# ScalarE builds the diagonals of the early units one by one, and VectorE's and TensorE's orders in an early unit change

**Profile.** How to read it: one execution, slowest core, us unless ns; L and a number is a source line. 1 busy time by engine, 2 the same in 40 slices (tenths; PEclk the granted TensorE clock), 3 DMA queues, 4 the chain that set the end, 5 groups by cost and what they waited for, 6 DMA issues and landing times.

```text
span 4789.0 us, 72459 instructions
## 1 busy us (share of the span) xinstructions
PE 3990.8 (83%) x22455; PEld 3205.4 (67%) x22455; DVE 3733.9 (78%) x12786; ACT 1887.0 (39%) x4941; POOL 3156.5 (66%) x3340
## 2 busy tenths in 40 slices
PE   3477677777777777777779999999999999999998
PEld 3366566666666665665567777777777777777776
DVE  7799998888887877767777777787777778777772
ACT  3344444343444434434323333434343343433433
POOL 0476666666666555555567777777777777777774
PEclk8688888888888888888999999999999999999999
DMA  2354554544444444444444343433433343343332
GB/s 75 92 166 144 153 154 146 150 148 135 150 140 148 138 130 140 140 129 134 126 136 120 106 119 106 119 106 106 119 106 118 106 119 106 106 119 106 106 106 73
DMA packets 281682, 592.19 MB, mean 124 GB/s; under 512 B 60480, under 2 KB 165056, under 8 KB 280000
## 3 DMA queue, kind: packets, MB, share of 16 engines
q0 software_dynamic: 159744, 436.42, 31.6%
q1 hardware_dynamic: 121536, 150.96, 9.9%
HBM read 572.85 MB, written 14.29 MB: 123 GB/s over the span
## 4 chain that ended last, share of the span: by engine, by line
PE 56%; DVE 19%; issue 11%; POOL 9%; ACT 3%; DMA 1%; DVEq 0%; POOLq 0%; ACTq 0%
PE ps L704 22%; PE ps L726 11%; PE ps L741 11%; POOL big L559 9%; PE ps L635 4%; DVE big L1118 4%; PE ps L731 3%; PE ps L637 2%; ACT big L961 1%; DVE big L1350 1%; PE ps L718 1%; DVE hit L1317 1%; DVE row_f L1319 1%; ACT big L937 1%; DVE hit L1315 1%
## 5 line engine op out<-in xcount | busy, mean ns | idle before, releaser
L559 POOL DMA_INDIRECT big<-kv_table,row_no x3328 | 3154.6, 948 | 1535.9 <-issue 1015.0
L704 PE MATMUL ps<-big 128*128 128x256 f32 x6656 | 1518.2, 387 | 38.4 <-DVE big L1333 16.6
L704 PEld LDWEIGHTS ps<-big 128*128 128x128 f32 x6656 | 1292.3, 196 | 229.1 <-issue 31.8
L635 PE MATMUL ps<-big 128*128 128x198 bf16 x2704 | 523.4, 307 | 497.1 <-DVE big L1118 494.2
L1350 DVE TENSOR_SCALAR_CACHE_REDUCE big<-ps 128x512 f32<-128x512 f32 x576 | 398.2, 692 | 646.7 <-PE ps L726 643.1
L741 PE MATMUL ps<-big 128*128 128x128 f32 x5616 | 760.7, 280 | 58.4 <-ACT big L961 41.9
L726 PE MATMUL ps<-big 128*128 128x512 f32 (+3 forms) x1568 | 722.4, 571 | 92.7 <-DVE big L1350 85.4
L950 ACT ACTIVATE big<-big,nmax 128x512 f32<-128x512 f32 (+3 forms) x784 | 521.0, 666 | 689.6 <-DVE nmax L1364 689.3
L741 PEld LDWEIGHTS ps<-big 128*128 128x128 f32 x5616 | 683.4, 192 | 111.2 <-ACT big L961 80.1
L635 PEld LDWEIGHTS ps<-big 128*128 128x128 bf16 x2704 | 308.3, 120 | 565.2 <-DVE big L1118 506.3
L961 ACT COPY big<-ps 128x512 f32<-128x512 f32 (+3 forms) x784 | 413.9, 543 | 459.0 <-PE ps L731 458.5
(11 more groups left out here) (148 smaller groups left out, 3835.2 us busy)
## 6 DMA issues: line engine op xcount, KB each, us to landing
big<-adj_cols SPq DMA_DIRECT2D x338, 256.0 KB, 3.6
big<-kv_table,row_no POOLq DMA_INDIRECT x3328
kv_spill<-big SPq DMA_DIRECT2D x48, 256.0 KB, 3.7
big<-kv_spill SPq DMA_DIRECT2D x8, 1536.0 KB, 7.5
big<-kv_spill SPq DMA_DIRECT2D x8, 1280.0 KB, 7.2
big<-kv_spill SPq DMA_DIRECT2D x8, 1024.0 KB, 6.0
big<-kv_spill SPq DMA_DIRECT2D x8, 768.0 KB, 5.0
big<-kv_spill SPq DMA_DIRECT2D x8, 512.0 KB, 4.2
```

What stands on the lines that cost most here:

```text
L559: nc.gpsimd.indirect_dma_start(rows_of(n)[:, k, :], None, kv_table[:, :], bass.IndirectOffsetOnAxis(ap=row_no[:, n.ring, k:k + 1], axis=0) ...
L635: pe.matmul(ps[:, B_G[nt], hh * HC:(hh + 1) * HC], gates[:, s % RG, hh, nt * P:(nt + 1) * P], split_flat[:, at:at + HC], start=(m == 0 and ...
L704: mm = pe.matmul(ps[:, B_KV, 0:256], diag[:, n.d, k, :], rows[:, k, :], start=(k == 0), stop=(k == TOPK - 1))
```

**Starting point.**

| what | us |
|---|---|
| time, median of 3 runs (lowest to highest) | 4789.54 (4788.38 to 4795.92) |
| the profiled execution, its time | 4790.8 |
| its span in the profile | 4789.0 |
| VectorE busy | 3733.9 (78%) |
| TensorE matmuls busy | 3990.8 (83%) |
| ScalarE busy | 1887.0 (39%) |
| GpSimd busy | 3156.5 (66%) |

**Task.**

```python
x = x + _L0_gnn_ref(_layernorm(x), adj, W, a, gamma, beta)
x = x + _L0_ffn_ref(_layernorm(x)[None], Wq_pk, pk_keys, Wq, keys_table, values_table, Wo)[0]
# in _L0_ffn_ref
q = (x @ Wq).reshape(b, n, HEADS, DIM) * DIM ** (-0.5)
kv_scores, indices = _pk(x, Wq_pk, pk_keys)        # top 16 of each half, top 16 of their sums, softmax
k = einsum('bnhk,bnhkd->bnhd', kv_scores, keys_table[ind])
v = einsum('bnhk,bnhkd->bnhd', kv_scores, values_table[ind])
sim = where(causal, einsum('bihd,bjhd->bhij', q, k), neg)
out = einsum('bhij,bjhd->bhid', softmax(sim), v)
return out.reshape(b, n, HEADS * DIM) @ Wo
```

**Modification.** For early units `spread` only divides the weights, and ScalarE writes the 16 diagonals, one instruction each. The late units keep the one VectorE instruction, with a semaphore of their own. In an early slot VectorE adds the output of the unit before and divides the weights between the reads of the logits; TensorE does all graph steps behind the row sums and asks for the scores between the logits. The ring of gates has 9 places for 8, five passes for six are done in three slots, and the masks made early in a slot are counted otherwise.

```diff
-SHORT_PASSES = 6
+SHORT_PASSES = 5
-    RG, RM, RA = 8, 5, 3
+    RG, RM, RA = 9, 5, 3
-        wrec = sb("wrec", [P, 1])
-        wts = sb("wts", [P, TOPK])
+        wrec = sb("wrec", [P, RC])
+        wts = sb("wts", [P, RC, TOPK])
 # TensorE, early_slot
-                first, second = steps[:(len(steps) + 1) // 2], steps[(len(steps) + 1) // 2:]
                     logits(n, c)
                     if c == 0 and before is not None:
                         out_part(before)
-                scores(ahead)
-                for s in first:
-                    graph_step(s)
+                    if c == min(1, chunks[n.t] - 1):
+                        scores(ahead)
                 sum_rows(nxt)
...
                     turn(n, c)
-                    for s in second[c * len(second) // nch:(c + 1) * len(second) // nch]:
+                    for s in steps[c * len(steps) // nch:(c + 1) * len(steps) // nch]:
                         graph_step(s)
 # ScalarE
+            def diagonals(n):
+                act.wait_ge(wts_ready, n.u + 1)
+                if n.u >= 2:
+                    act.wait_ge(kv_ps, n.u - 1)
+                for k in range(TOPK):
+                    ins = nc.scalar.activation(diag[:, n.d, k, :], ident[:], ACT.Copy, scale=wts[:, n.ring, k:k + 1])
+                ins.then_inc(diag_ready, 1)
                 if ahead is not None:
                     weights(ahead)
+                if diag_for is not None and not diag_for.late:
+                    diagonals(diag_for)
                 if late_masks is not None:
                     mask_pairs(*late_masks)
-                        mid = min(a + 2, b)
+                        mid = max(a, min(b, RM + steps_done(v - 1) // 2))
 # VectorE, spread
-                after(mark(nc.vector.reciprocal(wrec[:], wsum[:, b:b + 1])))
-                after(mark(nc.vector.tensor_scalar(wts[:], wexp[:, b, :], wrec[:, 0:1], None, ALU.mult)))
+                after(mark(nc.vector.reciprocal(wrec[:, b:b + 1], wsum[:, b:b + 1])))
+                if not n.late:
+                    nc.vector.tensor_scalar(wts[:, b, :], wexp[:, b, :], wrec[:, b:b + 1], None, ALU.mult).then_inc(wts_ready, 1)
+                    return
+                after(mark(nc.vector.tensor_scalar(wts[:, b, :], wexp[:, b, :], wrec[:, b:b + 1], None, ALU.mult)))
 # VectorE, slot
+                def between(c):
+                    if c == 0 and before is not None:
+                        add_part(before)
+                    if c == 1 and diag_for is not None:
+                        spread(diag_for)
...
+                        if not n.late:
+                            between(c)
                         continue
...
-                if before is not None:
+                if before is not None and (n.late or nch < 2):
                     add_part(before)
-                if diag_for is not None:
+                if diag_for is not None and (n.late or nch < 3):
                     spread(diag_for)
```

More of the change, by code:

```diff
@@ L391, in build @@
         dve_tick = sem("dve_tick")
+        wts_ready = sem("wts_ready")
         diag_ready = sem("diag_ready")
+        diag_late = sem("diag_late")
         kv_ps = sem("kv_ps")
@@ L697, in sum_rows @@
             def sum_rows(n):
-                pe.wait_ge(diag_ready, n.u + 1)
+                if n.late:
+                    pe.wait_ge(diag_late, n.u - UA + 1)
+                else:
+                    pe.wait_ge(diag_ready, n.u + 1)
                 pe.wait_ge(rows_in[n.rb], n.rows)
@@ L942, in keys_values, with slot @@
                 nc.scalar.copy(key_tile(n, n.t), ps[:, B_M, P:2 * P]).then_inc(qk_ready, 1)
-            def slot(n, nxt, ahead, early_masks=None, late_masks=None, kept=None):
+            def slot(n, nxt, ahead, diag_for=None, early_masks=None, late_masks=None, kept=None):
                 act.wait_ge(nmax_ready, n.u + 1)
@@ L973, in early_part @@
                     weights(unit(u))
+                for u in range(2):
+                    diagonals(unit(u))
                 keys_values(unit(0), False)
@@ L977, in early_part @@
                         a, b = masks_done(v), masks_done(v + 1)
-                        mid = min(a + 2, b)
-                        slot(unit(v), unit(v + 1), unit(v + AHEAD), (a, mid), (mid, b), block_at(v - 3))
+                        mid = max(a, min(b, RM + steps_done(v - 1) // 2))
+                        slot(unit(v), unit(v + 1), unit(v + AHEAD), unit(v + 2), (a, mid), (mid, b), block_at(v - 3))
                         for k in range(2):
@@ L983, in early_part @@
                     else:
-                        slot(unit(v), unit(v + 1), unit(v + AHEAD))
+                        slot(unit(v), unit(v + 1), unit(v + AHEAD), unit(v + 2))
             act.wait_ge(wide_ready, 1)
@@ L1333, in spread @@
                 nc.vector.tensor_tensor(diag[:, n.d, :, :], ident_ps.unsqueeze(1).to_broadcast([P, TOPK, P]),
-                                        wts[:].unsqueeze(2).to_broadcast([P, TOPK, P]), ALU.mult).then_inc(diag_ready, 1)
+                                        wts[:, b, :].unsqueeze(2).to_broadcast([P, TOPK, P]), ALU.mult).then_inc(diag_late, 1)
             def add_part(n):
```

**Forecast.** A loop between VectorE and TensorE was taken to bound the early units; savings of 51, 98, 82 and 20 us, about 250, less ten for handshakes, gave 4550 us, range 4470 to 4660.

**Outcome.** The edit saved 5.0% of the run time.

The changed kernel takes 4550.95 us (median; 4543.68 to 4552.23), the kernel before 4790.21 us in the runs beside it: a ratio of 0.9495, 95% interval 0.9479 to 0.9512, or 239 us less. The profiled execution has a span of 4541.9 us; it is the fastest of the four, 7 us under the median.

A forecast was written before the change was run, and what follows sets the result against it.

The forecast's parts named there:

- The loop: Early units: VectorE reads logits, builds diagonals in 2.29 us, then makes gates, while TensorE idles 4.53 us before its graph steps.
- the gathers as a floor close below: GpSimd in early slots: 1.25 us for a gather with its issue gap, so 20.0 us a slot.
- the size of the sum: Early units: savings of 51, 98 and 82 us, perhaps 20 more from the stretch ahead, about 250 us.
- the row sums no longer stand behind the gates: TensorE's early queue: it sums rows while VectorE makes gates; graph steps come later, gates ready; no size of its own.
- the diagonals take ScalarE at most 4.3 us a slot: 16 added ScalarE instructions an early slot at 0.27 us, the time of a same-size copy; ScalarE becomes 14.8 us busy.
- the row sums wait for the diagonals about as long as the logits take plus a microsecond or two: TensorE's row sums in early slots: ScalarE's diagonals come after the end of the unit before, hence this wait.
- other floors: Early slots: VectorE's 17.5 us of work plus some 2 us waiting for logits, and GpSimd's 20.0 us of gathers.
- the slots become 21.3, 21.6 and 21.6 us in three stretches: Early slots, from 25.7, 23.3 and 24.0 slots of 23.3, 25.8 and 25.0 us; saving 51, 98 and 82 us.
- the stretch ahead: Early units before the three stretches, where VectorE is fuller: may give 20 us more.
- the ten us taken off for handshakes: Deducted from the sum of about 250 us for what the engines' handshakes give back.

**Why the prediction was right.**

Forecast were 4550 us, 4470 to 4660; measured 4550.95 us. The loop, the gathers as a floor close below and the size of the sum were right. The prediction gave the new order no size of its own and had wrong what holds the slots after the change; that the sum came out within 1 us is luck.

The main cause is the 2.29 us that VectorE spent on the diagonals between the logits and the gates of an early slot. With the diagonals moved to ScalarE and all orders left as they were the kernel took 4566 us where the kernel before took 4790: 224 of the 239 us, 2.32 us for each of 96 slots. With as much throwaway work put back on VectorE in that place it took 4780 us, and with the same work at the end of the slot 4656 us. So it is VectorE's time on the way from logits to gates, and more than half of the same work is hidden where VectorE waits.

- That a loop between VectorE and TensorE bounds the early units: shown. With the new order alone, and VectorE busy for the same 1877 us of the early stretch, the kernel took 4651 us, so the amount of work is not the bound.
- That the row sums no longer stand behind the gates, given as the second part of the gain: alone the new order saves 139 us; on top of the moved diagonals it saves 16 (4566 to 4551 us). Both shorten the same loop, and each takes most of what the other would. TensorE's wait for gates did vanish (434 us before), but the row sums then wait for ScalarE's diagonals, 166 us, and TensorE for VectorE's reads of the logits, 109 us for 85. The 16 us are a difference: on top of the moved diagonals the order costs 31 us in the first 24 early units, where half of the 166 us lie, and saves 52 us in the last 24; the two stretches profiled differ by 27 us in all.
- That the diagonals take ScalarE at most 4.3 us a slot, which makes it 14.8 us busy: the 16 instructions took 4.77 us. They read a scale from memory and last 388 ns each, where the copy used for the estimate lasts 272; they overlap, one starting every 0.29 us. ScalarE is busy for 15.0 us a slot from 1400 to 2000 us (408.64 us in 27.3 slots). The Trainium skill, "ScalarE: Activation LUTs", section "What ACT_TABLE_LOAD costs", puts an instruction with one such operand at 280 ns and 0.833 ns for each element, overlapping its successor by 93 ns: an estimate of 387 ns and 4.79 us for sixteen. The trace agrees, with 388 ns and 4.77 us.
- That the row sums wait for the diagonals about as long as the logits take plus a microsecond or two: in a slot at 1104 us they start 5.5 us behind the first logits, 2.75 of them idle; the mean wait over the early slots is 1.7 us (166 us in 96).
- That GpSimd's 20.0 us of gathers a slot are a floor close below: right, but it is not what held the slots. With half the gathers the kernel took 4538 us, 13 less, with intervals that overlap. ScalarE's diagonals did hold them: with half of the diagonals it took 4476 us. The prediction booked them as a wait and named other floors. Behind them the gathers come next by the times, as forecast: with half of the diagonals the first 48 early units pass in 20.3 us each, and in 24 of them the row sums wait until some 2.9 us behind the issue of their last gather.
- That the slots become 21.3, 21.6 and 21.6 us in three stretches, which with 20 us from the stretch ahead saves 250 us: the early stretch lost 249.7 us, but its parts miss in both directions. Cut by the units that passed in the stretch ahead and in the three stretches, the slots became 21.2, 21.0, 22.0 and 21.9 us and saved 17, 66, 90 and 76 us, where 20, 51, 98 and 82 were booked. The lengths had been read off two floors, 19.5 and 20.0 us, with a margin; what held the slots was a third thing, ScalarE, at about the height of that margin. The last stretch was counted as 24.0 slots, but 20 early units pass in it and late ones fill the rest.
- No run shows the ten us taken off for handshakes. In their place the late units took 3.3 us more, and the profiled run is 7 us under the median.
- The sum has no term for TensorE's clock, yet 69 of the 249.7 us are shorter busy time of the same matmuls, at a granted clock of 0.91 for 0.87; the other 180 are idle time of TensorE.

What stays open: why the new order costs time in the first early units and saves it in the last ones was not tested by a run of its own, nor were the ring of gates and the number of short passes tested apart from the order, and no run halved diagonals and gathers together.

**What to carry to other kernels.**

Ask of an instruction not how long its engine is busy but whether another engine waits behind it in that engine's queue: the same 2.1 us of VectorE work cost 2.2 us a slot ahead of the gates and 0.9 at the slot's end. A slower copy of the work on an idler engine (4.77 us for 2.29) is a gain in full as long as it ends before its reader gets there: with the old order TensorE waited 1.2 us in all for the moved diagonals, with the new order 166. Two changes that shorten the same loop do not add: time each alone before counting both, and by stretches, as one can cost in one stretch what it saves in another.

**What the runs showed of the hardware.**

The row sums of a unit (32 matmul passes) took 7.17 us at a granted clock of 1.00, and 8.86 us in the slot at 1104 us, behind 2.75 us of idle time; the clock granted in the first 3.2 us of the slower one was 0.65 of full speed, between the two levels of 1.2 and 2.4 GHz, so part of it ran at the lower one:

```profile
1592.40:1599.50 7.10, 7.10 (x34) 6.27 (x34) 6.85 (x25) 6.50 (x15) 5.42 (x6) 1.00 0.78 248
...
1109.80:1113.00 3.20, 3.20 (x10) 2.63 (x11) 1.14 (x3) 3.20 (x7) 2.59 (x3) 0.65 0.39 114
```

So a wait of TensorE can cost more than its length, here about 1.7 us beyond its 2.75. In the whole early stretch the same 9824 matmuls were busy for 1734.6 us at a granted clock of 0.87 before, and for 1665.2 us at 0.91 after. The kind that stands behind the wait is the slower one. Before, the graph steps stood there, at 309 ns a matmul, and the row sums took 395 ns; after, the row sums stand there, at 430 ns, and the graph steps take 249:

```profile
L704 PE MATMUL ps<-big 128*128 128x256 f32 x3074 | 722.9, 395 | 1.2 <-ACT xT L904 1.2
L635 PE MATMUL ps<-big 128*128 128x198 bf16 x2496 | 487.9, 309 | 446.0 <-DVE big L1118 445.6
...
L709 PE MATMUL ps<-big 128*128 128x256 f32 x3074 | 811.5, 430 | 232.3 <-ACT big L911 170.5 <-ACT xT L916 52.2 <-issue 9.4
L637 PE MATMUL ps<-big 128*128 128x198 bf16 x2496 | 337.7, 249 | 0.0
```
